# Two reorderings in the experts stage of a TensorE-bound model kernel

### Which function is being tuned?

```python
def _L0_ffn_ref(hidden_states, router_w, router_b, gate_up_proj, gate_up_proj_bias, down_proj, down_proj_bias):
    ...
    logits = x @ router_w + router_b
    top_w, sel = jax.lax.top_k(logits, TOP_K)
    top_w = jax.nn.softmax(top_w, axis=-1)
    tok_w = jnp.zeros((T, E), x.dtype).at[jnp.arange(T)[:, None], sel].add(top_w)

    def body(acc, params):
        Wgu, bgu, Wd, bd, w_e = params
        gu = x @ Wgu + bgu
        gate, up = jnp.split(gu, 2, axis=-1)
        act = (up + 1.0) * quick_gelu(gate)
        out = act @ Wd + bd
        return (acc + out * w_e[:, None], None)
```

### What does the change do?

On VectorE `hidden` of both halves of an expert is now issued ahead of `weighted` of both. On TensorE the last two down products of a chunk (experts 6 and 7, in part c) each come later by one place. On GpSimd the low part of expert 0, half 0 comes after the low part of the squares. ScalarE's order stays.

```diff
 # GpSimd, step
                     if c:
                         rest(m, E - 1, 1)
-                    if b:
-                        rest(i, 0, 0)
                     if a:
                         pool.wait_ge(s["sq_hi"], j + 1)
...
                     if b:
+                        rest(i, 0, 0)
                         rest(i, 0, 1)
...
 # TensorE, step
                         up(i, bpar, 0)
                         by_weight(i, bpar, 0)
-                    if c:
-                        down(m, E - 2)
                     if a:
                         pe.wait_ge(s["const_r"], 2)
                         pe.wait_ge(s["h_lo"], j + 1)
...
                         up(i, bpar, 1)
                         by_weight(i, bpar, 1)
                     if c:
-                        down(m, E - 1)
+                        down(m, E - 2)
                     if a:
                         pe.wait_ge(s["sq_lo"], j + 1)
...
+                    if c:
+                        down(m, E - 1)
                     if b:
                         up(i, bpar, 2)
...
 # VectorE
                 def expert(i, e):
-                    for c in range(2):
-                        hidden(i, e, c)
-                        weighted(i, e, c)
+                    hidden(i, e, 0)
+                    hidden(i, e, 1)
+                    weighted(i, e, 0)
+                    weighted(i, e, 1)
...
                     if b:
                         hidden(i, 4, 0)
+                        hidden(i, 4, 1)
                         weighted(i, 4, 0)
...
                     if b:
-                        hidden(i, 4, 1)
                         weighted(i, 4, 1)
                         hidden(i, 5, 0)
+                        hidden(i, 5, 1)
                         weighted(i, 5, 0)
...
                     if b:
-                        hidden(i, 5, 1)
                         weighted(i, 5, 1)
```

### What did one profiled run look like?

How to read it: one execution, slowest core, us unless ns; L and a number is a source line. 1 busy time by engine, 2 the same in 40 slices (tenths; PEclk the granted TensorE clock), 3 DMA queues, 4 the chain that set the end, 5 groups by cost and what they waited for, 6 DMA issues and landing times. The chain is left out here.

```text
span 3061.6 us, 53095 instructions
## 1 busy us (share of the span) xinstructions
PE 2675.6 (87%) x14540; PEld 2284.4 (75%) x14540; DVE 2241.8 (73%) x6777; ACT 2056.3 (67%) x4409; POOL 1141.6 (37%) x1368
## 2 busy tenths in 40 slices
PE   8789999999999999599999999988885777777766
PEld 6578888888888888589999999956654555555555
DVE  4366677667667664577777777784669999999997
ACT  1255555565665554577777777676578999999986
POOL 0033344344344334366666666603202222222221
PEclk9899999999999999799999999999987888787878
DMA  8432332332332331200000000000000000000000
GB/s 322 131 75 70 77 71 64 77 75 62 75 77 64 70 77 39 72 1 1 0 0 0 0 0 0 0 0 0 0 0 1 4 9 6 8 6 8 6 9 14
DMA packets 101217, 120.13 MB, mean 39 GB/s; under 512 B 18609, under 2 KB 93745, under 8 KB 100978
## 3 DMA queue, kind: packets, MB, share of 16 engines
q1 hardware_dynamic: 100674, 117.95, 14.6%
q10 hardware_dynamic: 432, 0.99, 0.1%
HBM read 38.66 MB, written 4.72 MB: 14 GB/s over the span
## 5 line engine op out<-in xcount | busy, mean ns | idle before, releaser
L958 POOL TENSOR_TENSOR moe_g_lo<-moe_hid,moe_g_hi 128x384 fp32r<-128x384 f32 x384 | 388.8, 1018 | 279.2 <-ACT moe_g_hi L1114 258.7
L1213 DVE SCALAR_TENSOR_TENSOR moe_hid<-banks,moe_up_b,moe_gel 128x384 f32<-128x384 f32 x384 | 236.3, 615 | 135.5 <-ACT moe_gel L1106 135.5
L569 PE MATMUL banks<-att_u_hi,att_m_lo 128*128 128x288 f32 x1024 | 330.9, 323 | 2.7 <-DVE att_z L836 1.3
L1106 ACT ACTIVATE moe_gel<-banks,moe_up_b 128x384 f32<-128x384 f32 x384 | 223.5, 582 | 149.6 <-PE banks L1011 143.8
L570 PE MATMUL banks<-att_u_hi,att_m_hi 128*128 128x288 f32 x1024 | 302.1, 295 | 0.0
L571 PE MATMUL banks<-att_u_lo,att_m_hi 128*128 128x288 f32 x1024 | 301.2, 294 | 0.0
L1009 PE MATMUL banks<-moe_x_hi,moe_w_lo 128*128 128x384 f32 x768 | 270.4, 352 | 23.9 <-DVE moe_hid L1213 19.6
L518 POOL TENSOR_TENSOR att_zs<-att_z 128x576 f32<-128x576 f32 x128 | 201.8, 1599 | 191.5 <-ACT att_z L734 126.5
L1011 PE MATMUL banks<-moe_x_hi,moe_w_hi 128*128 128x384 f32 x768 | 258.7, 337 | 0.0
L1010 PE MATMUL banks<-moe_x_lo,moe_w_hi 128*128 128x384 f32 x768 | 258.4, 336 | 0.0
L1221 DVE TENSOR_TENSOR moe_hid<-moe_hid,banks 128x384 f32<-128x384 f32 x384 | 213.1, 555 | 47.4 <-PE banks L1019 9.1
(11 more groups left out here) (368 smaller groups left out, 8193.4 us busy)
## 6 DMA issues: line engine op xcount, KB each, us to landing
x<-in_x SPq DMA_DIRECT2D x32, 858.0 KB, 4.7
att_kk<-att_k_hi SPq DMA_DIRECT2D x256, 72.0 KB, 2.1
att_kk<-att_k_lo SPq DMA_DIRECT2D x256, 72.0 KB, 2.1
att_qq<-att_q_hi SPq DMA_DIRECT2D x256, 72.0 KB, 2.1
att_qq<-att_q_lo SPq DMA_DIRECT2D x256, 72.0 KB, 2.1
out_tokens<-pat_final SPq DMA_DIRECT2D x24, 192.0 KB, 2.1
fold_w<-in_att_w SPq DMA_DIRECT2D x1, 2048.0 KB, 17.7
moe_stage<-in_moe_up SPq DMA_DIRECT2D x8, 256.0 KB, 3.2
```

The lines of the kernel that those rows point to most:

```text
L569: mm(out, w["m_lo"][:, m], u_hi[:, of_head(h)], start=h == 0, stop=False)
L958: nc.gpsimd.tensor_tensor(g_lo[e % 2][:, half_], hid[e % 2][:, half_], g_hi[e % 4][:, half_].bitcast(F32), ALU.subtract).then_inc(s["g_lo" ...
L1106: f(gel[c][:, :], bank[2 * c][:, 0:CHUNK], ACT.Gelu_apprx_sigmoid, bias=up_b[:, 4 * e + c:4 * e + c + 1]).then_inc(s["gelu"], 1)
L1213: v.scalar_tensor_tensor(out=rows, in0=bank[2 * c + 1][:, 0:CHUNK], scalar=up_b1[:, m:m + 1], in1=gel[c][:, :], op0=ALU.add, op1=ALU.mult) ...
```

### How fast was the old version?

| | before |
|---|---|
| time, median of three | 3070.98 us (3065.46 to 3072.82) |
| time of the profiled execution | 3063.41 us |
| its span | 3061.6 us |
| PE busy over the span | 2675.6 us, 87% |
| DVE, ACT, POOL busy over the span | 73%, 67%, 37% |
| in the 200 us from 1500 on: PE, PEld | 195.05, 186.96 us |
| in the same stretch: DVE, ACT, POOL | 146.41, 145.31, 125.71 us |
| granted clock of TensorE in that stretch | 1.00 |
| `hidden` (DVE), 384 of them | first 1265.9, last 1991.2 us |

### Did it help?

Run time stayed within half a per cent, down by 0.35%.

The changed kernel took 3058.85 us (median of seven, 3057.79 to 3061.19) and the kernel before 3070.57 us (median of seven, 3065.46 to 3072.82). The ratio is 0.9965, with a 95% interval of 0.9953 to 0.9977: faster by 0.35%, where 3095 us and slower was forecast. The time lies inside the stated range of 3050 to 3122 us, but on the other side of the kernel before.

The account below looks back on a forecast made before the run. TensorE was taken to set the pace in the experts stage; 1.3 + 1.0 - 0.85 - 0.5 - 0.2 was given as about +0.8 to +1.2 us a chunk, over some 23 chunks +18 to +28 us: 3095 us, range 3050 to 3122.

Parts of the forecast that it names:

- the wait of `by_weight` and the transposes: On TensorE, `by_weight` of experts 6 and 5 and the transposes of w3 wait for later token weights: 0.5 to 1.6 us.
- The stalls of 0.43 and 0.42 us before experts 5 and 6 go: TensorE's second and third stalls, from `hidden` queued behind small router operations on VectorE, both go: 0.85 us a chunk.
- Experts 7 and 0 get their high parts later, and a stall of about 1.3 us at h_lo appears: Expert 7's `high` ends 0.96 us later, h_lo slips to about 1604.3, TensorE wants it at 1602.96: about 1.3 us.
- The 0.89 us stall before expert 3 shrinks to about 0.4, the small one behind it goes: ScalarE reaches expert 2's gelu about as late as TensorE: 0.89 us shrinks to about 0.4, 0.2 us behind it goes.
- About 23 chunks like the one read, starting from 3070 us: In the experts stage, +0.8 to +1.2 us a chunk over some 23 chunks gives +18 to +28 us.
- The strongest way to the other side: ScalarE's idle time absorbs h_lo's slip: 1 to 1.5 us a chunk gained, near 3045 us; over 0.3% faster given 0.24.

### Why was the prediction wrong?

The forecast was 3095 us, slower by 0.8 to 1.2 us a chunk. The changed kernel took 3058.9 us against 3070.6, faster by 0.35%. Two steps failed: the wait of `by_weight` and the transposes was taken as 1.0 us and measured 0.42, and one fast chunk was multiplied by their number, although the executions of the kernel before also hold a slower form of it (31.05 us instead of 30.27), which the change removes.

**The main cause of the measured gain.** In the kernel before, VectorE's 24-column add of the token weights and GpSimd's 1.01 us subtraction for expert 5 begin within 0.02 us of each other in every late chunk (the last 20 of 24). When the subtraction wins, the add takes 1.03 us instead of 0.18, the second `hidden` of expert 5 waits behind it, TensorE's stall before the second half of expert 6 is 1.22 us instead of 0.42, and the chunk takes 31.05 us instead of 30.27. In one trace of the kernel before 1 of 20 late chunks was like that, in another 8. With one wait added that keeps the subtraction behind the add, and nothing else changed, the kernel took 3059.8 us against 3076.3 beside it (ratio 0.9945), with the two forced together 3076.9. The change shifts the subtraction to 0.09 us behind the start of the add, and none of its late chunks has the slow form: 3058.9 us. Its first three steps, which in the kernel before had two slow operations each and took 31.6 us, have one and take 30.8, 2.4 us in all. TensorE's and GpSimd's part of the change does not bring this: alone, it shortened an undisturbed chunk by 0.3 us, but the slow add came in 14 of 20 late chunks, and the kernel took 3065.8 us against 3068.8 beside it.

How many slow chunks the timed executions of the kernel before had can only be estimated. The kernel with the added wait took 3059.8 us; the slow add of the first three steps, 0.7 us each, brings that to 3061.9; to 3070.6 it is 8.7 us, or 11 chunks at 0.78 us. This compares times that were not taken side by side, and the kernel before itself had medians of 3070.6, 3068.8 and 3076.3 us in three sets of executions, so the 11 is rough. That the races explain most of the gain is therefore shown for the 16.6 us of the added wait, and inferred for the 11.7 us of the change.

The Trainium skill has the mechanism, in SBUF — State Buffer, section "Who interferes with whom": VectorE and GpSimd share a pair of SBUF ports under an exclusive lock, a VectorE instruction contends for it when both its inputs are in SBUF and the GpSimd instruction reads SBUF, or when it runs in a two-port mode, and whoever issues first keeps the other out for the whole instruction. The traces agree: the slowed operations are such an add (0.88 to 1.03 us in the kernel before), a comparison with both inputs in SBUF (0.98) and a cast within SBUF (0.99 to 1.01), they end within 0.04 us of the subtraction, and `weighted`, whose second input is in PSUM, took 553 to 557 ns in all of its 384 instances in the kernel before, 287 of which began during a GpSimd subtraction. A VectorE subtraction of 3 columns with both inputs in SBUF took 0.29 to 0.30 us when it began 0.75 us into a GpSimd one, and ended with it; in the changed kernel, where none was running, it took 0.16. Which casts are held is not settled: two of 24 columns, begun 0.47 and 0.56 us into such a subtraction in the changed kernel, took their usual 0.17 us.

**Step by step.**

- *The stalls of 0.43 and 0.42 us before experts 5 and 6 go.* Right. With `hidden` put ahead for these two experts alone the kernel took 3048.2 us against 3068.8 beside it (ratio 0.9931), and a chunk 29.77 us.
- *Experts 7 and 0 get their high parts later, and a stall of about 1.3 us at h_lo appears.* Right: 1.35 us. It was priced as paid in full, though, and the next step shows that it is not a cost of its own.
- *The 0.89 us stall before expert 3 shrinks to about 0.4, the small one behind it goes.* Right: 0.24 to 0.41 us. The stall at h_lo and this one belong to one chain through ScalarE, from the gelu of expert 0 through square, Ln, Exp and two table loads to the gelu of expert 2. With TensorE's old order under VectorE's new one, the h_lo stall fell to 0.31 us, the other grew to 1.31, and the chunk stayed at 30.33 us. The real price of the later weighting is 0.56 us a chunk, the difference on VectorE between reordering all experts and reordering two.
- *`by_weight` of experts 5 and 6 and the transposes wait 0.5 to 1.6 us, taken as 1.0.* This term was mis-sized: it measured 0.18 + 0.24 = 0.42 us. VectorE ran its small operations back to back (0.9 us from the first to the last in the changed kernel), and `weighted` ended at 1625.30, when TensorE had just got there. As written, the terms 1.3 + 1.0 - 0.85 - 0.5 - 0.2 add up to +0.75 us, a little under the stated +0.8 to +1.2. With the measured sizes the sum is 1.35 + 0.42 - 0.85 - 0.56 - 0.20 = +0.2 us a chunk, and the chunk lengthened by 0.05. Over 23 chunks that is +1 to +5 us, close to no change.
- *About 23 chunks like the one read, starting from 3070 us.* This is the step that had the sign wrong. The chunk of 30.27 us was the fast form, and the 3070 us were not made of it. The slow form stood in the trace: three steps of 31.6 us and one of 31.03. The prediction priced only the operations in their 0.18 us form, so it missed what the change would spare.
- *The strongest way to the other side: ScalarE idles 0.5 to 1 us before most gelus, catches up, and only the removed stalls count.* It did not happen in that way. In the kernel before, ScalarE idled 0.7 to 1.14 us before five of the sixteen gelus of a chunk, all of experts 3 to 7, 0.3 to 0.5 us before the first, and at most 0.06 us before the five from expert 0, half 1 to expert 2, half 1, where the chain runs. That chain grew by 0.44 us (8.48 against 8.04 us); the gain has another source.

What is not settled: the undisturbed chunks and the first steps give the change -0.7 us against a kernel before without late collisions (3 steps 2.4 us shorter, the first 0.6 longer, 19 chunks 0.05 to 0.06 longer each), whereas 3061.9 - 3058.9 is 3 us. The remaining 2.3 us are within the 3.4 us by which the changed kernel's own times vary, and within the 5 us by which the program outside this stage varied over eight traces. Nor is it known what decides the race in a given chunk, or why the kernel before lost it more often in some executions than in others.

### What carries over to other kernels?

Before one chunk is multiplied by the number of chunks, list the periods of all of them: two values for the same code can mean that something is decided by a race, and the timed median may be made of the other value. A small VectorE operation that takes the length of a GpSimd one is worth a look at what both were reading; one wait on the engine that has time to spare removed 0.5% here, against the kernel before run beside it. And reorder only the instructions that stand behind the obstacle: moving two experts' products ahead gained 0.7%, the collisions avoided included, and doing it on VectorE for all eight left a gain of 0.2% (0.35% with the rest of the change), for it made each chunk 0.56 us longer, mostly through ScalarE's chain.

### What did the runs show of the hardware that was not expected?

A VectorE add of 24 columns, 0.18 us alone, took 0.88 to 1.04 us in all 64 cases of the eight traces in which it began 0.005 to 0.18 us after a GpSimd subtraction over 384 columns, and the subtraction took 1.00 to 1.02 us. In all 34 cases in which the add began only 0.001 to 0.004 us after the subtraction, it took 0.18 us and the subtraction 1.06. So either of the two can be the one that waits, and a few nanoseconds of the recorded starts part the two outcomes. The starts and lengths that the profile gives for GpSimd are rough, but there is no exception among the 98.

The outcome of this race differed from chunk to chunk within one execution (8 of 20 lost). With the add never slow the program took 3059.8 us, and with it slow in every late chunk 3076.9 us.
